# Attention output with queries on partitions: probabilities as the stationary operand

**Profile.** One profiled execution on the slowest core, in us unless ns is written; L12 is line 12 of the kernel. 1 busy time (PEld: TensorE's weight loads), 2 busy tenths in 40 slices (PEclk: granted clock), 3 DMA queues, 4 the chain that ended last, 5 costly groups with the idle time before them and its releaser, 6 DMA issues.

```text
span 436.1 us, 7304 instructions
## 1 busy us (share of the span) xinstructions
PE 338.6 (78%) x2057; PEld 272.3 (62%) x2057; DVE 212.4 (49%) x1012; ACT 177.7 (41%) x403; POOL 145.4 (33%) x174
## 2 busy tenths in 40 slices
PE   5752999989898979999349999998789949994000
PEld 4341566546565547665239999998789949994000
DVE  3671655468257954764406376111011135763693
ACT  3652164416731661736314725433134404432350
POOL 3000000000000000377724436777777764554021
PEclk9965899999989996999759999999899969998555
DMA  5999101010101001014146546674766785654511
GB/s 154 247 201 189 45 6 50 0 48 2 48 0 48 2 0 48 21 50 151 53 55 203 191 140 220 198 228 160 169 231 221 251 282 186 214 185 140 179 48 48
DMA packets 66517, 53.54 MB, mean 123 GB/s; under 512 B 16328, under 2 KB 53200, under 8 KB 66480
## 3 DMA queue, kind: packets, MB, share of 16 engines
q1 hardware_dynamic: 61936, 43.70, 36.2%
q0 software_dynamic: 4544, 9.38, 6.7%
HBM read 15.95 MB, written 16.66 MB: 75 GB/s over the span
## 4 chain that ended last, share of the span: by engine, by line
PE 40%; DVE 15%; POOL 14%; DMA 11%; issue 7%; ACT 6%; SPq 5%; DVEq 0%; POOLq 0%
POOL sorted_x L488 14%; PE psS L766 11%; PE psO L775 11%; PE psO L750 6%; DMA stage_up<-in_L_ffn_w_up_dram 5%; DMA xin<-sorted_x 4%; SPq L371 3%; DVE QK L942 2%; PE psS L757 2%; PE psW L713 2%; ACT QK L570 2%; PE psW L693 2%; PE psW L721 1%; PE psS L654 1%; PE psS L652 1%
## 5 line engine op out<-in xcount | busy, mean ns | idle before, releaser
L488 POOL DMA_INDIRECT sorted_x<-rec,slots x64 | 61.5, 961 | 196.1 <-DVEq L1031 177.2
L495 POOL DMA_INDIRECT results<-yo,rows x78 | 76.3, 978 | 60.9 <-DVE yo L1061 39.3
L775 PE MATMUL psO<-wdn,probs 128*128 x624 | 85.2, 281 | 1.6 <-ACT probs L587 1.4
L766 PE MATMUL psS<-xe,w_tile 128*128 128x128 f32 x624 | 86.1, 283 | 0.1
L587 ACT ACTIVATE probs<-psS 128x512 f32<-128x512 f32 x78 | 46.6, 597 | 94.2 <-PE psS L766 94.2
L775 PEld LDWEIGHTS psO<-wdn,probs 128*128 128x128 f32 x624 | 78.0, 196 | 3.1 <-issue 3.1
L766 PEld LDWEIGHTS psS<-xe,w_tile 128*128 128x128 f32 x624 | 79.3, 199 | 0.3 <-issue 0.3
L1061 DVE COPY yo<-psO 128x128 f32<-128x128 f32 x78 | 22.7, 291 | 107.8 <-PE psO L775 92.3
L623 ACT ACTIVATE probs<-psS,neg_log_s,r_k 128x1024 f32<-128x1024 f32 x32 | 38.5, 1202 | 63.3 <-PE psS L654 63.3
L750 PE MATMUL psO<-probs,V 128*128 128x512 f32 x128 | 62.2, 611 | 0.0
L757 PE MATMUL psS<-ident,xin 128*128 128x128 f32 x78 | 22.4, 289 | 22.2 <-DMA xin<-sorted_x 22.2
(11 more groups left out here) (192 smaller groups left out, 407.6 us busy)
## 6 DMA issues: line engine op xcount, KB each, us to landing
w_tile<-wup SPq DMA_DIRECT2D x78, 256.0 KB
sorted_x<-no_token SPq DMA_DIRECT2D x2, 2535.0 KB, 24.4
xin<-sorted_x SPq DMA_DIRECT2D x78, 64.0 KB
X<-in_L_attn_x_dram SPq DMA_DIRECT2D x4, 512.0 KB, 4.8
stage_up<-in_L_ffn_w_up_dram SPq DMA_DIRECT2D x8, 256.0 KB, 2.6
stage_dn<-in_L_ffn_w_down_dram SPq DMA_DIRECT2D x8, 256.0 KB, 2.9
QK<-results SPq DMA_DIRECT2D x4, 512.0 KB, 4.6
V<-results SPq DMA_DIRECT2D x4, 512.0 KB, 7.0
```

What stands on the lines that cost most here:

```text
L488: pool.indirect_dma_start(xs[h][:, :], bass.IndirectOffsetOnAxis(ap=slots[:, h, c, t:t + 1], axis=0), rec[:, h * HT + t, :], None).then_in ...
L495: pool.indirect_dma_start(zs_dram[h][:, :], bass.IndirectOffsetOnAxis(ap=rows[:, h, i:i + 1], axis=0), yo[:, t % OUTS, :], None).then_inc( ...
L766: ins = pe.matmul(psU[:, t % 2, part], w_tile[:, t % RING, part], xe[:, t % 2, :], start=True, stop=True)
L775: ins = pe.matmul(psY[:, t % 2, :], hT[:, t % 2, c * P:(c + 1) * P], w, start=(c == 0), stop=(c == IC - 1))
```

**Starting point.**

| | us |
|---|---|
| median of 3 runs (lowest, highest) | 440.59 (440.24, 442.02) |
| profiled execution: time | 437.8 |
| profiled execution: span | 436.1 |
| TensorE matmuls busy | 338.6 (78%) |
| TensorE weight loads busy | 272.3 (62%) |
| VectorE busy | 212.4 (49%) |
| ScalarE busy | 177.7 (41%) |
| GpSimd busy | 145.4 (33%) |
| products with V (line 750), 128 matmul instructions | 62.2 |

**Task.**

```python
x: [4, 1024, 128]                      # B, S, D
def attn(x):                           # on the layer-normed x
    q, k, v = x @ Wq.T + bq, x @ Wk.T + bk, x @ Wv.T + bv
    scores = layer_norm(q) @ layer_norm(k).T / sqrt(D)
    attn = sigmoid(scores - log(S))
    out = attn @ v
    return (out @ Wo.T + bo) * layerscale
x = x + layernorm(attn(layernorm(x)))
x = x + layernorm(ffn(layernorm(x)))   # 8 experts of width 512, the best 2 of each token, gated
```

**Modification.** The product with V swaps its operands: a block of 128 queries of the probabilities is stationary and V (128 keys x 128 features) moves. Eight such products fill the eight 128-column regions of psO, with queries on partitions. The copy to oT and the two transpose steps of each batch are gone; VectorE reads psO itself (`project`), with the same bias and the same sums of squares, in one piece placed behind the last product of a batch. The next batch's first product waits for the two bias additions, instead of for the copy.

```diff
         def back(b):
-            later = int(b == B - 2)
             early = int(b == HB - 1)
-            return {1 + later: [("pj", b, 0)], 2 + later: [("pj", b, 1)], 7 - early: [("nT", b, 0), ("nT", b, 1), ("lg", b, 0)]}
+            return {7 - early: [("nT", b, 0), ("nT", b, 1), ("lg", b, 0)]}
...
-        plan += [("step", NJ, s) for s in (("pj", B - 1, 0), ("pj", B - 1, 1))]
...
                 elif what == "pv":
-                    if J % BT == BT - 1:
-                        act.wait_ge(pv_done, J + 1)
-                        if J // BT > 0:
-                            act.wait_ge(step_done, number[("pj", J // BT - 1, 1)] + 1)
-                        act.activation(oT[:, :], psO[:, :], ACT.Copy).then_inc(oT_ready, 1)
+                    pass
...
-                elif kind == "pj":
-                    pe.wait_ge(oT_ready, b + 1)
-                    for t in range(GT):
-                        tt = g * GT + t
-                        ins = pe.transpose(W[:, t * P:(t + 1) * P], oT[:, tt * P:(tt + 1) * P], ident[:, :])
...
                 pe.wait_ge(probs_ready, J + 1)
                 if j == 0 and b > 0:
-                    pe.wait_ge(oT_ready, b)
-                for g in range(QG):
-                    cols = slice(g * 512, (g + 1) * 512)
-                    ins = pe.matmul(psO[:, cols], V[:, b % 2, j, :], probs[:, J % 2, cols], start=(j == 0), stop=(j == BT - 1))
+                    pe.wait_ge(proj_drained, b)
+                for q in range(BT):
+                    part = slice(q * P, (q + 1) * P)
+                    first, last = j == 0 and q % GT == 0, j == BT - 1 and q % GT == GT - 1
+                    ins = pe.matmul(psO[:, part], probs[:, J % 2, part], V[:, b % 2, j, :], start=first, stop=last)
                 ins.then_inc(pv_done, 1)
...
-                        pe.wait_ge(oT_ready, B)
+                        pe.wait_ge(proj_drained, B)
...
+            def project(b):
+                dve.wait_ge(pv_done, BT * (b + 1))
+                bias = b_row[:, 3:4, :].to_broadcast([P, GT, D])
+                for g in range(QG):
+                    ins = dve.tensor_tensor(proj[:, g * GT:(g + 1) * GT, :], psO[:, g * 512:(g + 1) * 512].rearrange("p (t d) -> p t d", d=D), bias, ALU.add)
+                ins.then_inc(proj_drained, 1)
+                dve.wait_ge(proj_drained, b + 1)
+                for t in range(BT):
+                    own.up(dve.tensor_tensor_reduce(out=scrap[:, t % GT, :], in0=proj[:, t, :], in1=proj[:, t, :], scale=1.0, scalar=0.0,
+                                                   op0=ALU.mult, op1=ALU.add, accum_out=ss[:, 2, t:t + 1]))
+                    if t % GT == GT - 1:
+                        dve.wait_ge(own.sem, own.n)
...
-                elif kind == "pj":
-                    bias = b_row[:, 3:4, :].to_broadcast([P, GT, D])
-                    ins = dve.tensor_tensor(proj[:, g * GT:(g + 1) * GT, :], W.rearrange("p (t d) -> p t d", d=D), bias, ALU.add)
-                    ins.then_inc(dve_drained, 1)
-                    dve.wait_ge(dve_drained, dve_at[s])
-                    for t in range(g * GT, (g + 1) * GT):
-                        own.up(dve.tensor_tensor_reduce(out=scrap[:, t % GT, :], in0=proj[:, t, :], in1=proj[:, t, :], scale=1.0, scalar=0.0,
-                                                       op0=ALU.mult, op1=ALU.add, accum_out=ss[:, 2, t:t + 1]))
-                    dve.wait_ge(own.sem, own.n)
...
+                elif what == "pv":
+                    if J % BT == BT - 1:
+                        project(J // BT)
```

More of the change, by code:

```diff
@@ L216, in build_program @@
         pv_done = sem("pv_done")
-        oT_ready = sem("oT_ready")
+        proj_drained = sem("proj_drained")
         qk_std = sem("qk_std")
@@ L326, in build_program @@
             final_beside.setdefault(BESIDE + n * (STEPS - 1 - BESIDE) // len(pieces), []).append(piece)
-        READERS = {"wa": "A", "gt": "V", "wv": "A", "wb": "A", "wc": "A", "xT": "A", "qkv": "V", "qT": "AV", "kT": "AV", "pj": "V",
+        READERS = {"wa": "A", "gt": "V", "wv": "A", "wb": "A", "wc": "A", "xT": "A", "qkv": "V", "qT": "AV", "kT": "AV",
                    "nT": "A", "lg": "V", "wu": "A", "wd": "A", "rt": "V"}
```

**Forecast.** The chain of waits through the first scatter was taken to bound the kernel. Products +2, transposes -1.8 and VectorE's block +1 gave about +1.2 us, so 441.8 us, range 438.0 to 448.0.

**Effect.** Run time went up by 0.88%.

| | before | changed |
|---|---|---|
| median of 14 runs each, us | 440.83 | 444.97 |
| lowest and highest, us | 438.89, 443.77 | 442.39, 447.62 |
| profiled execution, time / span, us | 437.8 / 436.1 | 442.6 / 440.9 |

The ratio is 1.0088 with a 95% interval of 1.0057 to 1.0119: about 3.9 us slower. The time lies in the stated range; of the three outcomes it is "slower by over 0.5%" (given 0.37), not the one held likeliest (within 0.5%, 0.45).

What follows compares the result with a forecast made beforehand.

Steps and rivals of the forecast that it cites:

- The chain: Waits leave attention at the first scatter (180.81 us), so only what delays it, about 23 of 32 key tiles, moves the end.
- The products: Product with V: eight 128-column matmuls take 1.80 us a key tile instead of 1.72; counted as +2 us over 23 tiles.
- The fear of 0.273 us a matmul (450 us): Product with V: 128-column matmuls at 0.273 us cost 2.18 us a tile; with boundary stalls 450 us; slower had 0.37.
- Transposes and the copy: Before the first scatter: two batches lose 0.9 us of transposes each, -1.8 us; ScalarE's 1.02 us copy mostly ran beside TensorE.
- The block on VectorE: Batch boundaries: bias and squares in one 3.3 us piece delay the first drain 2.7 us, most given back; +1 us over two.

**Why the forecast of 441.8 us missed the slowdown.**

**The main cause.** The change costs 3.9 us (0.88%), and about 2.9 of them (some 1.2 to 4.6, by the intervals of both ratios) come from the eight sums of squares that now run in one piece with the bias additions on VectorE, right where the next batch starts. With only the squares put back beside the next two key tiles, and the rest of the change kept, the kernel was 0.22% (interval -0.01 to 0.45%) above the kernel before, instead of 0.88% (0.57 to 1.19%). With the zero fill of the scatter tables moved behind the first weight loads in both kernels, the same edit was worth 0.43%, 1.9 us, but there the intervals overlap. What the block does can be read off the time from the start of a batch's last product to the expert weight step behind it ("boundary"), and from there to the product behind the next batch's query transposes ("then"). The last column is the time from the first product to the first scatter. All are us in the one trace of each kernel:

| kernel | first boundary | then | second boundary | first product to first scatter |
|---|---|---|---|---|
| before | 10.26 | 15.23 | 10.25 | 129.04 |
| changed | 12.59 | 14.12 | 11.26 | 131.12 |
| changed, squares out of the block | 10.29 | 15.74 | 10.28 | 130.28 |
| before, zero fill late | 10.26 | 15.24 | 10.27 | 130.60 |
| before, zero fill late, product in eight pieces | 10.33 | 15.31 | 10.33 | 130.10 |
| changed, zero fill late | 12.73 | 14.10 | 12.40 | 134.61 |
| changed, zero fill late, squares out of the block | 10.29 | 14.11 | 10.28 | 128.22 |
| changed, zero fill late, TensorE fed in the gap | 11.26 | 14.11 | 11.26 | 129.94 |

The numbers fall into three parts. The block makes TensorE wait, net 1.0 us a boundary (11.26 against 10.26), 2.0 us before the first scatter. The stretch after it is 1.1 us shorter, since a transpose step and its bias additions no longer stand there; that came with the squares out of the block as well (14.11 with late fill; in the other trace half clock stood in that stretch, 15.74). And where the gap in TensorE's work is followed by half clock, the boundary is longer by another 1.1 to 1.5 us (12.40 to 12.73 against 11.26). The changed kernel's trace has that once in two boundaries; the trace of the changed kernel with the fill late, of its longest execution (435.77 us), has it twice. With three products of no use in the gap it is gone from both boundaries of the trace, though the wait stayed. In time that showed little: 430.31 us against 431.2 us for the middle of the four faster executions without those products, which is inside the spread (433.57 us is the median of all six). So the block is shown to cost, and the wait is the part of it that stands at every boundary of the traces; the clock's share is read from traces, and no time confirms it. The lines of the changed kernel's first boundary are a wait of 2.88 us up to 88.84 us, with clock 1.00, and then

```profile
89.72 1.20 PE L646 MATMUL psS<-qT_hi,kT_hi 128*128 128x512 f32 x1
90.72 0.63 PE L647 MATMUL psS<-qT_lo,kT_hi 128*128 128x512 f32 x1
```

where the second kind of row is 0.40 us at full clock. The granted clock was 0.57 over the 4 us behind that gap (half clock is 1.2 GHz of 2.4) and 1.00 where the gap was filled. The Trainium skill, "TensorE: Matmul & The Clock Gate", section "Part 1: The HAM clock gate", says that the array's default state is throttled and activity releases it; these two places agree with it, while the gap at the second boundary of the changed kernel, as long, left the clock at 1.00.

**The chain: right.** The forecast said that only what delays the first scatter moves the end. First scatter 4.9 us later, last landing 5.0, end 4.8.

**The products: right a tile, less than forecast in sum.** Forecast at 1.80 us a key tile from the experts' matmuls of 0.225 us each; measured 1.79, after 1.72. The forecast counted +2 us for them; in the pair of traces about 1.0 us of the delay of the first scatter is left for them when the start, the boundaries and the stretches behind them are taken off, and that holds differences of the clock too. With the product cut in eight and nothing else changed the kernel took 429.32 us against 429.66 (both with the fill late), so the term was not to be seen in the time. The fear of 0.273 us a matmul (450 us) fell with it. That figure was hardly the price of a lower clock, as the forecast had it: at a granted clock of 1.00 a group of four such products in the experts shows 1.06 us busy, 0.265 us each, though the next group starts 0.90 us behind it, so the busy times of neighbouring groups overlap. In the same way the new product has 66.7 us busy for 256 products, 0.26 us each, some of them at half clock (one group took 3.34 us), while a group of eight at full clock holds TensorE for 1.79 us.

**Transposes and the copy: about right.** The forecast had 0.9 us a batch for the transposes, -1.8 us in all. With the squares out of the block, the two stretches of the first boundary sum to 24.40 us, after 25.50 (both with the fill late and at full clock): 1.1 us a batch, for the transposes, the copy and the moved bias additions together.

**The block on VectorE: the failed step.** The forecast let the block cost 0.5 us a boundary, +1 us in all. It had VectorE's first drain 2.7 us later, which it was (5.16 us behind the start of the last product, after 2.46): of the 3.36 us that VectorE had idled there, all but 0.7 lay before the last product's end, and could not take the block. The forecast then had most of the 2.7 us given back. Up to the weight step only 1.7 us of it came back, and the net wait was 1.0 us a boundary, 2.0 us in all. The 1.1 us behind that are what the missing transposes pay and can't be counted here a second time. And TensorE's clock was left out of the step: a wait was priced at its length, though at one of the two boundaries the clock of what came next also fell, for another 1.3 us. Together the step cost 3.3 us in the changed kernel's trace, where the forecast had 1. A fall of the clock in the profile before, to 0.61 over 120 to 124 us, stood behind 4 us in which TensorE was busy for 2.07, and could have warned:

```profile
116.00:120.00 4.00, 2.07 (x18) 1.66 (x16) 0.00 (x0) 2.65 (x5) 0.00 (x0) 1.00 0.00 0
120.00:124.00 4.00, 4.00 (x18) 2.92 (x18) 3.04 (x21) 1.20 (x2) 0.00 (x0) 0.61 0.00 0
```

**The start of attention: not in the forecast.** 2.8 of the 4.8 us between the two profiled executions stand before the first product; the forecast had nothing there. From the first product to the first scatter the delay is 2.1 us, against the forecast's 1.2.

**What stays open.** The 2.8 us before the first product come from a weight load that waits for the zero fill of the scatter tables; its landing was 41.7, 44.7 and 46.4 us in the three traces with that fill in its place (before, changed, changed with the squares out of the block). The change has no instruction there. The latest of the three landings stands in a kernel that was only 0.22% above the one before, which speaks against a landing fixed by the program; but with the fill moved the change cost 2.0 us by the ratios (3.9 by the medians of all six executions), so a part of the 3.9 us may be a later landing. Whether it depends on the program was not settled. Nor is it shown how often, over many executions, half clock follows a boundary, and so how the 2.9 us divide: 2.0 us are the two waits, and the rest fits the clock but was not separated from it. In one trace with the squares out of the block half clock stood behind both boundaries as well.

**What to carry to other kernels.**

Work that was spread over several steps can come back as one uninterrupted piece on the engine that drains the next stage's banks; here that piece of 3.3 us made TensorE wait 2.88 us. So place the reading of the accumulator where it must be, and whatever does not free a buffer (here the sums of squares) later. A gap in TensorE's work is to be priced with the clock that follows it, not at its length alone; where a trace shows full clock up to a boundary, ask what a gap of 3 us there does. Eight products of 128 columns in place of two of 512, with a weight load each, cost 0.07 us in 1.72 here: weight loads rose by 34 us in all and matmuls did not.

**What was not expected of the hardware.**

A gap of 2.88 us brought half clock right behind it in one boundary of the changed kernel, 88 to 92 us, and a gap of about the same length at the other, in the same trace, did not (clock 1.00 over 134 to 138 us, boundary 11.26 us). The times of that one program lie between 442.39 and 447.62 us over 14 executions; the two ends had mean granted clocks of 0.886 and 0.872. And moving two zero-fill transfers of 2.5 MB each behind the first weight loads made the kernel before 9.9 us faster, more than twice what the change cost.
